# Graph attention on one core: waiting for two free row slots at a time instead of eight

**Profile.** One profiled execution on the slowest core, in us unless ns is written; L12 is line 12 of the kernel. 1 busy time (PEld: TensorE's weight loads), 2 busy tenths in 40 slices (PEclk: granted clock), 3 DMA queues, 4 the chain that ended last, 5 costly groups with the idle time before them and its releaser, 6 DMA issues. The chain is left out here.

```text
span 7876.1 us, 92000 instructions
## 1 busy us (share of the span) xinstructions
PE 4902.3 (62%) x20272; PEld 3673.7 (47%) x20272; DVE 3711.1 (47%) x10912; ACT 2475.0 (31%) x5104; POOL 5289.5 (67%) x5407
## 2 busy tenths in 40 slices
PE   4644444444443578777877775666666666666499
PEld 3533333333333455555556553444444444444266
DVE  6522222222222333333333334777777777777611
ACT  3533333333332122222222222333333333333111
POOL 0277777777776777777777774777777777777131
PEclk7555555555555577766677767777777777776699
DMA  4332222222222333333333333666666666666220
GB/s 151 85 80 78 83 79 81 81 78 81 81 78 76 82 82 81 86 88 83 81 82 85 89 82 85 187 191 192 193 189 187 190 199 188 188 191 187 79 91 20
DMA packets 588849, 903.65 MB, mean 115 GB/s; under 512 B 170033, under 2 KB 314905, under 8 KB 588055
## 3 DMA queue, kind: packets, MB, share of 16 engines
q0 software_dynamic: 204288, 353.98, 18.8%
q1 hardware_dynamic: 218582, 334.15, 13.6%
q10 hardware_dynamic: 165440, 209.63, 7.9%
HBM read 712.32 MB, written 210.89 MB: 117 GB/s over the span
## 5 line engine op out<-in xcount | busy, mean ns | idle before, releaser
L1653 POOL DMA_INDIRECT att_rows<-ft_rows,edges x1760 | 1832.4, 1041 | 736.6 <-issue 493.5
L744 POOL DMA_INDIRECT conv_rows<-table,sources x1760 | 1666.8, 947 | 599.7 <-issue 531.8
L744 POOL DMA_INDIRECT nod_rows<-table,sources x1760 | 1678.7, 954 | 552.1 <-issue 532.8
L978 PE MATMUL conv_pm<-conv_rows,conv_hot 128*128 128x64 f32 x3520 | 853.4, 424 | 1269.5 <-DVE conv_rows L914 1269.3
L1866 PE MATMUL att_pm<-att_rows,att_sel 128*128 128x264 f32 x3520 | 1383.7, 542 | 317.3 <-issue 230.5
L978 PEld LDWEIGHTS conv_pm<-conv_rows,conv_hot 128*128 128x128 f32 x3520 | 783.6, 328 | 1343.8 <-issue 1329.0
L1866 PEld LDWEIGHTS att_pm<-att_rows,att_sel 128*128 128x128 f32 x3520 | 859.2, 264 | 636.8 <-issue 297.8
L1147 PE MATMUL nod_pm<-nod_rows,nod_sel 128*128 128x32 f32 x3520 | 645.7, 339 | 508.6 <-DVE nod_rows L1396 507.0
L1147 PEld LDWEIGHTS nod_pm<-nod_rows,nod_sel 128*128 128x128 f32 x3520 | 628.4, 264 | 597.7 <-DVE nod_rows L1396 550.3
L832 ACT ACTIVATE conv_hot<-iota,edges 128x128 f32<-128x128 f32 x1760 | 537.3, 388 | 1104.3 <-PE conv_pm L978 1079.5
L2007 DVE TENSOR_TENSOR sums<-sums,att_pm 128x264 f32 x1760 | 747.4, 425 | 227.4 <-PE att_pm L1866 166.4
(11 more groups left out here) (386 smaller groups left out, 6573.8 us busy)
## 6 DMA issues: line engine op xcount, KB each, us to landing
selections<-conv_hot ACTq DMA_DIRECT2D x220, 512.0 KB
nod_sel<-selections SPq DMA_DIRECT2D x440, 256.0 KB
att_sel<-selections SPq DMA_DIRECT2D x440, 256.0 KB
att_bc<-places SPq DMA_DIRECT2D x110, 512.0 KB
conv_rows<-table,sources POOLq DMA_INDIRECT x1760, 2.4
nod_rows<-table,sources POOLq DMA_INDIRECT x1760, 2.4
att_rows<-ft_rows,edges POOLq DMA_INDIRECT x1760
ft_rows<-nod_ft ACTq DMA_DIRECT2D x25, 544.0 KB
```

The source lines that it names most:

```text
L744: pool.indirect_dma_start(out=rows[:, k % SLOTS, :], out_offset=None, in_=table, in_offset=bass.IndirectOffsetOnAxis(ap=K.srct[:, k:k + 1] ...
L978: ins = nc.tensor.matmul(pm[i % RING][:, k, :], hot[:, q * QUAD // SECT % PARTS, (q * QUAD + k) % SECT, :], rows[:, (q * QUAD + k) % SLOTS ...
L1653: pool.indirect_dma_start(out=rows[:, k % SLOTS, :], out_offset=None, in_=K.ftd, in_offset=bass.IndirectOffsetOnAxis(ap=sources[:, k:k + 1 ...
```

**Starting point.**

| | before |
|---|---|
| time, median of three runs | 7891.57 us (7881.64 to 7893.34) |
| the profiled execution's own time | 7877.83 us |
| its span | 7876.1 us |
| TensorE matmul busy | 4902.3 us (62%) |
| VectorE busy | 3711.1 us (47%) |
| ScalarE busy | 2475.0 us (31%) |
| GpSimd busy | 5289.5 us (67%) |
| attention gathers (line 1653) | 1760, busy 1832.4 us, mean 1041 ns |
| idle of GpSimd just before them | 736.6 us, most of it "issue" 493.5 us |

**Reference program.**

```python
ft = (feat @ W).reshape(n, H, D)
a1 = jnp.einsum('nhd,hd->nh', ft, attn_l)
a2 = jnp.einsum('nhd,hd->nh', ft, attn_r)
e = jax.nn.leaky_relu(a1[src] + a2[dst], negative_slope=ALPHA)
m = jax.ops.segment_max(e, dst, num_segments=n)
ex = jnp.exp(e - m[dst])
s = jax.ops.segment_sum(ex, dst, num_segments=n)
alpha = ex / s[dst]
msg = ft[src] * alpha[:, :, None]
out = jax.ops.segment_sum(msg, dst, num_segments=n)
return jax.nn.elu(out.reshape(n, H * D))
```

**Change tried.** GpSimd waits at every second gather for two free slots, the one it is about to fill and the next, and no longer at every eighth for eight. The order of the gathers, the ring, its sections and their semaphores, and the other engines' programs stay as they were.

```diff
             for n in range(STEPS // SECT):
                 pool.sem_inc(taken, 1)
                 for k in range(n * SECT, (n + 1) * SECT):
-                    if k >= SLOTS and k % SECT == 0:
-                        pool.wait_ge(mm_done, k - SLOTS + SECT)
+                    if k >= SLOTS and k % 2 == 0:
+                        pool.wait_ge(mm_done, k - SLOTS + 2)
                     pool.indirect_dma_start(out=rows[:, k % SLOTS, :], out_offset=None, in_=K.ftd,
                                             in_offset=bass.IndirectOffsetOnAxis(ap=sources[:, k:k + 1], axis=0)
                                             ).then_inc(gathered[n % SECTS], 16)
```

**After the run.** The edit hardly moved the run time (-0.19%).

The kernel after takes 7873.49 us (median of 18 runs, 7866.35 to 7879.06), the kernel before 7889.13 us beside it (18 runs, 7881.64 to 7893.34): ratio 0.9981, 95% interval 0.9975 to 0.9987. That is faster by 15.6 us, 0.2%, where 95 us were forecast. In the run that was profiled the kernel after took 7866.35 us, its span is 7864.6 us.

What follows compares the result with a forecast made beforehand. The prediction took GpSimd's gathers, nearly pace-setting at 21.5 us of a 22.7 us block, to be held by slot waits: ceiling 156.7 us less about 60 leaves 95, so 7891.6 - 95 = 7797 us, range 7750 to 7862.

Steps and rivals of the forecast that it cites:

- The direction: Whole kernel: faster by over 0.2% given chance 0.88, within 0.2% 0.08, slower 0.04.
- the ceiling is 156.7 us, I take off about 60: Steady attention: GpSimd's 156.7 us wait for freed sections bounds the gain; two nearly equal chains and longer gathers leave about 95.
- the chain's own pace: VectorE in attention: busy 17.7 us a block, gaps not from gathers bring it near 21 to 21.5 us, like GpSimd.
- The way back to VectorE: Attention loop: late last section holds ScalarE 201.4 us in 85 cases; VectorE then waits 162.1 us for TensorE's products.
- The way to the other side: GpSimd's queue: each added wait stalls another 0.30 us, 660 add 198 us, giving about 7995 us; slower had chance 0.04.
- Lengthened gathers: GpSimd in attention: a denser VectorE lengthens more gathers, some 2.02 us against 0.95; part of the 60 us taken off.

**Why the prediction was wrong: it took the wait of an engine that is held back for the wait that paces.**

The direction was forecast rightly, the size was not: 95 us expected, 15.6 us measured, and 7873.5 us lies above the range (7750 to 7862).

- **The main cause.** Attention was paced by VectorE's chain, that is by VectorE's own program with the round trips to TensorE and ScalarE in it, and late gathers held it for only 19.2 us in all. Once GpSimd waited for two slots at a time, every second gather could be left out altogether and the loop over blocks took 2444.1 us instead of 2444.3 us. The kernel before stood at 2459.5 us. There were 15 us between it and the floor that the chain sets, and the change took all of them.
- **The step that failed** is the sum "the ceiling is 156.7 us, I take off about 60": it took GpSimd's whole wait for free slots as the most that could be gained, and 95 us as what would be. That wait was not time that the stage had lost. Slots come free at the pace of TensorE's sums, and TensorE's sums at the pace of VectorE; an engine that is a little quicker than the chain must wait for it, however finely it waits. Beyond the fixed 0.30 us ahead of each gather, that wait was 115 us before and 104 us after. Forty-two of the 156.7 us (139 waits of 0.30 us) were that fixed gap, and should not have been counted at all. What could be gained was the wait of the pace-setter for late rows, 19.2 us before and 4.5 us after.
- **The term that was mis-sized** is the chain's own pace, put at "near 21 to 21.5 us" a block, by taking some of VectorE's gaps for gaps that come from late gathers. It is 22.4 us (2444.1 / 109). The gaps were VectorE's own: four times a block it works out addresses on its instruction queue and idles for 0.8 us, at times for 1.35 us. The view of waits shows two of the four as "issue" (112.5 and 92.7 us in the kernel after) and puts most of the others down to TensorE's product (149.1 us), which by then had mostly arrived. With half of the gathers left out, so that they could not hold anything, moving that work behind a long multiplication took the loop from 2444.1 to 2122.6 us, 2.9 us a block.
- **The way back to VectorE**, from late slots over late rows and a waiting ScalarE, was real but carried little. ScalarE's 201.4 us of waiting for gathered rows did go (24.1 us after), as forecast. But ScalarE had time to spare: at the first VectorE instruction that needs its columns the wait was 19.2 us in all, and 4.5 us after. That is the gain. So the direction was forecast rightly, and by a way that exists, though it reaches VectorE at this line and not, as the prediction had it, at TensorE's products. The same line proves to be the true gauge: with sixteen slots waited for instead of eight, the wait there grew to 928.6 us, and the loop by 912.8 us. The 162.1 us that VectorE waited for TensorE's products, which the prediction laid to the gathers too, came to 149.1 us; with the gaps on "issue" ahead of the same additions it is 185.9 us before and 187.0 us after, so nothing of it went.
- **The way to the other side**, 0.30 us of stall for each added wait, did not happen: 880 satisfied waits added to the kernel before left it at ratio 1.0002 (0.9993 to 1.0011). The change adds 642 waits and not the 660 of the prediction, since the first 48 gathers wait for nothing; this changes no conclusion.
- **Lengthened gathers** were rightly named as a cost, and wrongly weighed as a small correction. They did not matter for this change, as GpSimd had slack. With VectorE's chain shortened by the moved address work GpSimd paced, and then they were worth a great deal: 189 us between two versions whose multiplication takes its weights from SBUF or from PSUM, against some 39 us for the moved address work alone.

How far the finer wait helps a quicker chain stays only roughly known: with VectorE's address work moved, the two ways of waiting differ by about 17 us (ratios 0.9932 and 0.9954, intervals 0.9918 to 0.9946 and 0.9941 to 0.9966, which overlap a little).

**What to carry to other kernels.**

When a producer waits for a ring's slots, ask first whether the consumer frees them as fast as it can: the price of a late producer stands at the first instruction of the pace-setting engine that waits for its data, not in the producer's own wait, nor in that of an engine between them that has time to spare. Leaving out half of the producer's work is a cheap test of the floor before the ring is tuned. Gaps on "issue" of the engine that paces can be work of its own queue; here, moving that work behind its longest instruction cost nothing. A wait that names another engine can hide such work too. Then look again, since the pace-setter may have changed.

**What the runs showed of the hardware.**

- A gather that GpSimd issues while VectorE multiplies rows with both operands in SBUF is held until the multiplication ends: a gather begun 0.26 us into a multiplication of 1.23 us took 1.80 us in place of 0.95 us. With one operand in PSUM the mean of all the gathers fell from 1090 to 980 ns, that of the gathers begun under the multiplication from 1473 to 948 ns, and the multiplication took 1244 ns instead of 1249. The Trainium skill says this in "SBUF — State Buffer", section "Who interferes with whom": a VectorE instruction with two SBUF inputs contends with a GpSimd instruction that reads SBUF, and one with at most one SBUF input, outside the 2-port modes, does not. These gathers agree, indirect DMAs whose row numbers lie in SBUF.
- A satisfied semaphore wait on GpSimd's queue does not show: 304.6 ns ahead of the next gather with it and 304.7 ns without, and at most 10 ns of the kernel's time each, for 880 of them.
- Working out four addresses from a loaded word on VectorE's queue left the engine idle for 0.8 us in the median ahead of lines 1950 and 1937; ahead of line 1950 about half of the gaps are of 1.35 us, and why is not known. Done behind the multiplication of 1.25 us, the same work left no gap on "issue" at line 1950 and a single one, of 0.2 us, at line 1937.
